# Attention with Wo centred and K in mid-slot, and the decay matrix taken over whole tiles

**Trace summary.** The page is one execution under the profiler, slowest core; times in us unless marked ns, Lnnn a source line. Parts: engine busy times, 40 slices in busy tenths (PEclk is TensorE's granted clock), DMA queues, the critical chain, the costliest instruction groups (busy, mean ns, idle before and its releaser), DMA issues.

```text
span 2090.4 us, 33652 instructions; the slowest of 8 cores (2076.8 to 2090.4 us)
## 1 busy us (share of the span) xinstructions
PE 1712.2 (82%) x11058; PEld 931.8 (45%) x11058; DVE 1407.8 (67%) x2286; ACT 1075.1 (51%) x1842; POOL 266.6 (13%) x393
## 2 busy tenths in 40 slices
PE   0426888888877777886079999999999999999997
PEld 0224555555544444553034444444444444444443
DVE  3314777777677767775058777777787787787784
ACT  2325666666667767774044444544544544544542
POOL 0001222222222222221000000000000000000000
PEclk9868898888888888997589999999999999999998
DMA  7156777777566666773920110110110110100100
GB/s 238 66 141 193 222 231 225 231 224 226 173 209 205 201 211 181 218 230 121 195 65 21 41 41 21 41 41 21 41 41 21 41 35 27 41 31 31 41 11 31
DMA packets 98874, 241.91 MB, mean 116 GB/s; under 512 B 8720, under 2 KB 50832, under 8 KB 94224
## 3 DMA queue, kind: packets, MB, share of 16 engines
q1 hardware_dynamic: 76480, 160.58, 25.2%
q0 software_dynamic: 22224, 79.18, 13.0%
HBM read 200.93 MB, written 42.47 MB: 116 GB/s over the span
## 4 chain that ended last, share of the span: by engine, by line
PE 60%; DVE 14%; ACT 10%; issue 8%; DMA 6%; DVEq 1%; POOL 1%; SPq 0%; ACTq 0%; POOLq 0%
PE F L745 21%; PE F1a L728 11%; PE F1b L728 11%; PE KO L654 6%; ACT s_wst L1175 2%; DMA s_b1x<-b 2%; PE TPa L711 2%; PE TPb L711 2%; DMA s_xin<-x 2%; PE KO L556 1%; PE F1a L732 1%; PE F1b L732 1%; ACT s_ksq L1155 1%; PE QBa L571 1%; DVE s_Ab L876 1%
## 5 line engine op out<-in xcount | busy, mean ns | idle before, releaser
L745 PE MATMUL F<-s_w2r,s_qhfm 128*128 128x512 fp8e4 x2048 | 464.6, 381 | 0.5 <-ACT s_qhfm L1314 0.5
L745 PEld LDWEIGHTS F<-s_w2r,s_qhfm 128*128 128x128 bf16 x2048 | 195.4, 98 | 214.3 <-issue 3.2
L728 PE MATMUL F1a<-s_w1r,s_qxfm 128*128 128x512 fp8e4 x1024 | 246.1, 384 | 5.0 <-ACT s_qxfm L1314 5.0
L728 PE MATMUL F1b<-s_w1r,s_qxfm 128*128 128x512 fp8e4 x1024 | 242.0, 379 | 0.0
L1324 ACT ACTIVATE s_gel<-F1a,s_c1col 128x1024 f16<-128x1024 f32 x64 | 71.0, 1110 | 197.9 <-PE F1a L732 197.9
L654 PE MATMUL KO<-s_wo,s_Yfm 128*128 128x512 bf16 x512 | 169.1, 504 | 3.7 <-ACT s_Yfm L1240 2.9
L1213 ACT ACTIVATE s_E<-s_E,s_ebias 128x128 f32<-128x128 f32 x512 | 156.2, 388 | 24.9 <-POOL s_E L462 24.7
L728 PEld LDWEIGHTS F1a<-s_w1r,s_qxfm 128*128 128x128 bf16 x1024 | 101.0, 99 | 128.9 <-issue 10.8
L728 PEld LDWEIGHTS F1b<-s_w1r,s_qxfm 128*128 128x128 bf16 x1024 | 98.8, 98 | 113.6
L1025 DVE TENSOR_REDUCE s_sm<-s_gel 128x1 f32<-128x4096 f16 x32 | 141.4, 4420 | 3.5
L1328 ACT ACTIVATE s_junk<-s_gel 128x1024 f16<-128x1024 f16 x128 | 135.3, 1057 | 11.7
(11 more groups left out here) (180 smaller groups left out, 3037.3 us busy)
## 6 DMA issues: line engine op xcount, KB each, us to landing
s_E<-lts SPq DMA_DIRECT2D x32, 1024.0 KB, 7.9
s_wst<-w1T POOLq DMA_DIRECT2D x64, 512.0 KB, 6.8
s_wst<-w2T POOLq DMA_DIRECT2D x64, 512.0 KB, 6.2
s_xin<-x SPq DMA_DIRECT2D x32, 512.0 KB, 6.8
s_Pb<-pts SPq DMA_DIRECT2D x64, 256.0 KB, 8.8
s_xres<-x SPq DMA_DIRECT2D x32, 512.0 KB, 4.5
x2s<-s_xres SPq DMA_DIRECT2D x32, 512.0 KB, 5.5
s_xq<-x2s SPq DMA_DIRECT2D x32, 512.0 KB, 4.1
```

The source lines that it names most:

```text
L728: i = e.matmul(F1[n % 2][:, half * 512:(half + 1) * 512], qxfm[c % 2][:, kc * 128:(kc + 1) * 128], w1r[:, lo:lo + 512], start=(kc == 0), s ...
L745: i = e.matmul(F2[:, eh * 512:(eh + 1) * 512], qhfm[:, kc * 128:(kc + 1) * 128], w2r[:, kc * D + eh * 512:kc * D + (eh + 1) * 512], start= ...
```

**Old kernel.**

| what | before |
|---|---|
| time, median of 3 runs | 2092.45 us (2089.63 to 2092.89) |
| time of the profiled execution | 2092.01 us |
| its span, slowest core (all: 2076.8 to 2090.4) | 2090.4 us |
| granted TensorE clock, by core | 0.913 to 0.916 of full speed |
| TensorE busy over the span | 1712.2 us (82%) |
| VectorE busy | 1407.8 us (67%) |
| ScalarE busy | 1075.1 us (51%) |
| GpSimd busy | 266.6 us (13%) |
| moved by DMA | 241.91 MB, mean 116 GB/s |
| 700 to 800 us: TensorE, VectorE, ScalarE, GpSimd busy | 77.55, 70.55, 68.28, 28.89 us |

**Computes.**

```python
def _layernorm(x, axis=-1, eps=1e-5):
    m = jnp.mean(x, axis=axis, keepdims=True)
    v = jnp.var(x, axis=axis, keepdims=True)
    return (x - m) / jnp.sqrt(v + eps)

# attention on x of 16 x 2048 x 1024, H = 16 heads of DK = 64
q, k, v = proj(Wq), proj(Wk), proj(Wv)
k = k / jnp.maximum(jnp.linalg.norm(k, axis=-1, keepdims=True), EPS)
k_bar = k.mean(axis=-1)
gamma = jax.nn.sigmoid(W_gamma * k_bar + b_gamma)
lam = jax.nn.sigmoid(W_lambda * k_bar + b_lambda)
rho = (1.0 - lam) * gamma
def step(S, inp):
    q_t, k_t, v_t, rho_t = inp
    r = rho_t[..., None, None]
    S = r * S + (1.0 - r) * jnp.einsum('bhv,bhk->bhvk', v_t, k_t)
    return (S, jnp.einsum('bhv,bhvk->bhk', q_t, S))
attention = jnp.einsum('btd,ed->bte', out, Wo)

# feed-forward: weights rounded to -1, 0, 1 by the mean of |w|, activations to 8 bits
scale = 1.0 / jnp.clip(jnp.mean(jnp.abs(w)), EPS, None)
weight_quant_fake = jnp.clip(jnp.round(w * scale), -1.0, 1.0) / scale

x = x + _layernorm(attention(_layernorm(x)))
x = x + _layernorm(ffn(_layernorm(x)))
```

**Patch.**

- The tiles of Wo lose the mean of each of their rows when they are cast to bf16: VectorE sums each tile's rows (centre_w), ScalarE adds the negative mean in the cast. The output projection then has zero mean over its 1,024 columns.
- The output projection is no longer copied to SBUF (fo, unload_o and ln_out_c go). VectorE takes its moments from KO in PSUM, and one scalar_tensor_tensor multiplies KO by the reciprocal deviation and adds x.
- GpSimd adds the token's bias to the masked decay matrix (one tensor_tensor over 128x2048); ScalarE takes the exponentials in two instructions of 128x1024.
- The output projection of chunk c is at the end of slot c, K's projection of chunk c+4 between the second half of the scores and the state update. The carried part of the attention output is issued ahead of the 16 matmuls within the chunk.
- The gate chain (norm, log, lr, rho) moves from the start of the even slot to the end of the slot before it. VectorE holds one slot's layer norm ahead of the scores.
- Of the 64 sum tiles VectorE takes every fourth instead of every second, ScalarE the rest. Five staging tiles instead of four, four output tiles instead of two. GpSimd issues the DMAs of a slot's tiles one slot later.
- The Pb rows lie in DRAM so that a partition reads one row of 4 KB instead of eight of 512 bytes. The broadcasts of E and Pb are issued apart.

```diff
         def mask(c):
             q.wait_ge(e_in[c % 3], 16 * (c // 3 + 1))
             L.done(q.affine_select(Eb[c % 3][:], Eb[c % 3][:], [[0, H], [1, CH]], ALU.is_ge, -1e30,
-                                   base=0, channel_multiplier=-1), mask_done)
+                                   base=0, channel_multiplier=-1), pool_step)
+            q.wait_ge(bias_ready, c // 2 + 1)
+            L.settle()
+            rows = Eb[c % 3][:].rearrange("p (h t) -> p h t", t=CH)
+            L.done(q.tensor_tensor(
+                rows, rows, ebias[(c // 2) % 2][:, (c % 2) * 16:(c % 2) * 16 + 16].rearrange(
+                    "p (h o) -> p h o", o=1).broadcast_to([128, H, CH]), ALU.add), mask_done)
...
-            if c + 2 < NTT:
+            for n in sum_at.get(c - 1, []):
+                next_tile(n)
+            for n in quant_at.get(c - 1, []):
+                put_tile(n)
+            if c % 2 and c + 2 < NTT:
+                mask(c + 2)
+            if c + 7 < NTT:
+                pow_in(c + 7)
+            if c % 2 == 0 and c + 2 < NTT:
                 mask(c + 2)
...
@@ tensor, slot c
             v_transposes(c)
             scores(c, 0)
-            if c:
-                o_proj(c - 1)
-            scores(c, 1)
             if i == 0 and p + 1 < NP:
                 gates(p + 1)
             if p + 1 < NP:
-                for k in range(2):
-                    qv_proj(p + 1, 4 * i + k)
-                    qn += 1
+                qv_proj(p + 1, 4 * i)
+            scores(c, 1)
+            if p + 1 < NP:
+                qv_proj(p + 1, 4 * i + 1)
+            if c + 4 < NTT:
+                k_proj(c + 4)
             if c + 6 < NTT:
                 in_transposes(c + 6)
             state_update(c)
-            if c + 4 < NTT:
-                k_proj(c + 4)
             y_out_(c)
             if p + 1 < NP:
                 for k in range(2, 4):
                     qv_proj(p + 1, 4 * i + k)
+            o_proj(c)
...
@@ vector
         def ln_out_a(c):
-            e.wait_ge(o_out, c + 1)
-            moments(fo, bns_o, mvo)
+            e.wait_ge(o_full, c + 1)
+            moments(KO, bns_o, mvo)
...
         def ln_out_b(c):
             e.wait_ge(r_out, c + 1)
-            L.done(e.scalar_tensor_tensor(smo[:, 2:3], mvo[:, 0:1], -1.0, smo[:, 1:2],
-                                          ALU.mult, ALU.mult), nmr_out)
+            e.wait_ge(xres_in[c % 2], 16 * (c // 2 + 1))
+            L.done(e.scalar_tensor_tensor(xres[c % 2][:], KO[:], smo[:, 1:2], xres[c % 2][:],
+                                          ALU.mult, ALU.add), x2_ready)
...
+        def centre_w(n):
+            col = absacc[:, n - 24:n - 23]
+            e.wait_ge(wst_in[n % 6], 16 * (n // 6 + 1))
+            step(e.tensor_reduce(col, stage_tile(n), AX.X, ALU.add))
+            L.settle()
+            L.done(e.tensor_scalar(col, col, -1.0 / D, None, ALU.mult), cen_ready)
...
@@ vector, slot c
+            if c >= 1:
+                ln_out_a(c - 1)
             if c < NTT:
                 decay_scores(c, 0)
+            if gating:
+                gate_om(p + 1)
+            if c >= 1:
+                ln_out_b(c - 1)
+            if c < NTT:
+                decay_scores(c, 1)
+            if gating:
+                gate_bias(p + 1)
+            if c < NTT:
                 weigh_v(c)
...
@@ scalar
+        def cast_centred(n):
+            e.wait_ge(cen_ready, n - 23)
+            L.done(e.activation(wsb[3][:, (n % 8) * D:(n % 8 + 1) * D], stage_tile(n), AF.Identity,
+                                bias=absacc[:, n - 24:n - 23]), wcast_s)
...
         def decay(c, half):
...
-            for h in range(8 * half, 8 * half + 8):
-                blk = Eb[c % 3][:, h * CH:(h + 1) * CH]
-                k = e.activation(blk, blk, AF.Exp, bias=ebias[p % 2][:, i * 16 + h:i * 16 + h + 1])
+            blk = Eb[c % 3][:, half * 1024:(half + 1) * 1024]
+            k = e.activation(blk, blk, AF.Exp)
...
-        def unload_o(c):
-            e.wait_ge(o_full, c + 1)
-            if c:
-                e.wait_ge(x2_ready, c)
-            L.done(e.copy(fo[:], KO[:]), o_out)
```

More of the change, by code:

```diff
@@ L190, in build_program @@
     wst_in = [sem("wst_in%d" % i) for i in range(6)]
-    fw_in = [sem("fw_in%d" % i) for i in range(4)]
-    wqo_st = [sem("wqo_st%d" % i) for i in range(2)]
+    fw_in = [sem("fw_in%d" % i) for i in range(5)]
+    wqo_st = [sem("wqo_st%d" % i) for i in range(4)]
     x_in = [sem("x_in%d" % i) for i in range(2)]
@@ L347, in store_gates, with spread_e @@
             q.dma_start(lt_d[p].rearrange("(r t) -> r t", t=CH), ltp[:, 0:CH]).then_inc(ltp_st, 16)
-            q.dma_start(pt_d[p], ltp[:, CH:2 * CH]).then_inc(ltp_st, 16)
-            q.wait_ge(ltp_st, 32 * (p + 1))
-        def spread(c):
+            for i in range(2):
+                q.dma_start(pt_d[p, i].rearrange("hp a t -> a hp t"),
+                            ltp[i * 16:(i + 1) * 16, CH:2 * CH]).then_inc(ltp_st, 16)
+            q.wait_ge(ltp_st, 48 * (p + 1))
+        def spread_e(c):
             p, i = c // 2, c % 2
@@ L375, in sync_program @@
         load_x(5)
+        load_x(6)
         store_gates(0)
-        spread(0)
-        spread(1)
-        load_x(6)
+        spread_e(0)
+        spread_p(0)
+        spread_e(1)
+        spread_p(1)
+        load_w(24, 32)
         load_x(7)
-        load_w(24, 32)
         load_x(8)
         for c in range(NTT + 1):
+            if 1 <= c and c + 8 < NTT:
+                load_x(c + 8)
             if c < NTT:
@@ L404, in sync_program @@
                 q.wait_ge(qv_full, 8 * NP)
-                for i in range(2):
-                    q.wait_ge(wqo_st[i], 32 * 16)
+                for i in range(4):
+                    q.wait_ge(wqo_st[i], 16 * 16)
                 for j in range(4):
@@ L484, in gpsimd_program @@
             if c == 1:
-                q.wait_ge(wcast_v, 16)
-                q.wait_ge(wcast_s, 16)
-                for k in range(4):
+                q.wait_ge(wcast_v, 12)
+                q.wait_ge(wcast_s, 20)
+                for k in range(5):
                     load_fw(k)
-            sums = sum_at.get(c, [])
-            quants = quant_at.get(c, [])
             if c >= 1:
@@ L631, in y_out_ @@
                 e.wait_ge(qp_ready, carried(c))
+            if not first:
+                for pc in range(8):
+                    e.matmul(AY[:, pc * 128:(pc + 1) * 128], Sbf[:, pc * 128:(pc + 1) * 128],
+                             Qp[:, pc * 128:(pc + 1) * 128], start=(pc % 4 == 0), stop=False)
             for pc in range(8):
-                if not first:
-                    e.matmul(AY[:, pc * 128:(pc + 1) * 128], Sbf[:, pc * 128:(pc + 1) * 128],
-                             Qp[:, pc * 128:(pc + 1) * 128], start=True, stop=False)
                 for hp in range(2):
@@ L640, in y_out_ @@
                                  kt[:, lo:lo + 64], Ab[:, h * 128:(h + 1) * 128],
-                                 start=first, stop=True)
+                                 start=first, stop=first or pc % 4 == 3)
             i.then_inc(y_full, 1)
@@ L985, in vector_program @@
                 add_state(c)
-            if c + 7 < NTT:
-                ln_in_a(c + 7)
-            if c >= 1:
-                ln_out_b(c - 1)
-            if c + 7 < NTT:
-                ln_in_b(c + 7)
-            if c == 0:
-                for n in range(24, 32, 2):
-                    cast_w(n)
             if c + 4 < NTT:
@@ L998, in vector_program @@
                     gate_max(p + 2)
+            if c + 7 < NTT:
+                ln_in_a(c + 7)
+            if i == 1 and c + 4 < NTT:
+                gate_z(p + 2)
+            if c + 7 < NTT:
+                ln_in_b(c + 7)
+            for n in quant_at.get(c, [])[:2]:
+                quant_tile(n)
+            if i == 1 and c + 4 < NTT:
+                gate_lr(p + 2)
             for n in quant_at.get(c, [])[2:]:
                 quant_tile(n)
-            for n in sum_at.get(c, [])[3:]:
-                if n % 2 == 0:
+            for n in sum_at.get(c, []):
+                if summed_by_vector(n):
                     sum_tile(n)
-            if c >= 1:
-                add_x(c - 1)
             if c == 13:
-                e.wait_ge(fw_abs_s, 32)
+                e.wait_ge(fw_abs_s, 48)
                 L.settle()
@@ L1254, in scalar_program @@
         unload_k(2)
+        gate_end(0)
         unload_k(3)
-        gate_end(0)
+        for pc in range(4):
+            unload_qv(0, pc)
         ln_in_c(6)
-        for pc in range(8):
+        gate_norm(1)
+        gate_log(1)
+        for pc in range(4, 8):
             unload_qv(0, pc)
+        gate_rho(1)
         decay(0, 0)
@@ L1264, in scalar_program, with weights @@
             last = p + 1 >= NP
-            if c < NTT and i == 0 and not last:
-                gate_norm(p + 1)
-                gate_log(p + 1)
-                gate_rho(p + 1)
-            if c + 1 < NTT:
-                decay(c + 1, 0)
```

(63 more changed lines are left out.)

159 lines of the change are left out of this document (72 added, 87 removed).

**Predicted.** A ring of handovers, no full engine, was taken to set the 26.4 us attention slot; at 22.6 us, 31 x 3.8 = 118 us less, minus some 5 for centring Wo: 2092 - 113, about 1978 us, range 1938 to 2020.

**After the run.** Faster: a run takes 1.6% less time than it did.

The changed kernel takes 2061.57 us where the kernel before takes 2092.67 (medians); the ratio is 0.9842, with a 95% interval of 0.9822 to 0.9862: a clear gain, but under 2%. That is 31 us less, where 1978 us had been forecast, 114 less. In some executions, one of the changed kernel's four among them (2181.4 us), the cores of one die are granted a lower clock (0.854 to 0.873 there, 0.915 to 0.918 on the other die) and the time is longer; the ratios, and the times given for the experiments, are of the executions without that. The profiled execution took 2057.24 us, on a span of 2055.3.

What follows compares the result with a forecast made beforehand.

Steps and rivals of the forecast that it cites:

- The busy times of the summing slots: Attention slots: forecast busy time a slot, TensorE 20.3 us, VectorE 17.5, ScalarE 14.4, GpSimd 8 to 12.
- the one to three times of the forecast: GpSimd's add over 128x2048, unpriced in any row, was put at one to three times the mask's 2.0 us.
- 2 us of handovers left: Attention slots: beside TensorE's 20.3 us of work only 2 us of handovers would remain, about 22.4 us a summing slot.
- The waits for ScalarE that the new order was to remove: Attention slots: TensorE waits for ScalarE's unloading of V and Yfm, 4.5 us a slot; it should then wait little.
- a little more where VectorE quantises: Rounding slots: slightly above the summing half's 22.4 us; 22.6 us was taken over all slots.
- the way to the other side: Gate rows, stores, broadcast, mask and longer add form one late chain delaying VectorE; 27 us a slot, 2110 us; slower 0.04.
- ScalarE's relief: Attention slots: 16 exponentials (4.9 us) become two passes (about 2.1), both fo passes (2.2) go, 1.25 weight tiles add 1.6; 14.4 left.

**Why the prediction was wrong.**

The forecast was 114 us less, and 31 were measured, in the forecast's direction. The forecast took every one of the 31 slots down from 26.4 to 22.6 us: 20.3 us of TensorE's work and some 2 us of handovers. On the slowest core they take 26.5. The summing slots (0 to 13, into which the sums of |w| are laid) became 15.3 us shorter in all and the rounding slots (14 to 29) 17.7 longer, so the gain that was measured is, in sum, the 22.2 us by which the first slot starts earlier and the 15.4 us behind slot 30, and the forecast had neither. Step by step:

**The busy times of the summing slots were right.** Over 300 to 400 us, at 4.02 slots, the changed kernel has TensorE busy 19.8 us a slot (20.3 was forecast), VectorE 17.5 (17.5), ScalarE 14.0 (14.4) and GpSimd 9.7 (8 to 12). The add takes 3.8 to 4.1 us in the mean, twice the mask's 2.0 and so within the one to three times of the forecast.

**"2 us of handovers left" was the step that failed, and most of all because the sum had no term for what GpSimd's add does to VectorE.** TensorE stands still for 5.1 us of a summing slot (24.9 less 19.8) and for 8.1 us of a rounding slot (27.95 at 212.84 busy us of 300); before it was 4.5 and 6.3 us. The waits for ScalarE that the new order was to remove are gone, and others came in their place. They are different ones in the two kinds of slot.

**In the rounding slots the add had a price for VectorE that the forecast put at nothing.** It counted the add as GpSimd's work alone and took "a little more where VectorE quantises". The rounding slots take 27.95 us, longer than before (26.84): 16 of them lost 17.7 us where some 61 less (16 x 3.8) had been forecast, the largest part of the missing gain. VectorE is busy 23.7 us of each instead of 19.3, because 4.3 us of standing still were added to four kinds of pass that do no more work than before: the two that round a tile of weights (s_wmk, s_wqo), the scaling of Q (s_Qp) and that of the state (s_Sm). These passes stand still while GpSimd works through the decay matrix: a pass of 0.69 us took 3.91 beside the add of 3.86. The new order in the slot lays GpSimd's select and add on these passes; before, the select fell mostly on VectorE's wait for K, on reductions of K and on the weighting of V, and these two kept their 1.22 us under it. With the add alone left out (and with it the token's bias) the kernel took 2030.1 us instead of 2061.6; with the select cut to one head as well, which leaves 15 heads unmasked, 2009.6, and all four kinds of pass were back at their old length. Two further selects in place of the add took as long as the add (ratio to the kernel before 0.9848 against 0.9842). That VectorE sets these slots was shown by itself: one rounding pass less a tile, which leaves out the clamp at -1, with GpSimd unchanged, took 2.6 us off each rounding slot, 3.0 in the mean of the cores (2017.2 us in all).

Which passes were held up is read from the trace: s_Qp and s_Sm, with two operands in SBUF, went from 1.22 and 0.69 us to 2.18 and 2.16, the two rounding passes, tensor_scalar instructions, from 0.69 and 0.70 to 0.86 and 1.00, while the weighting of V, which reads PSUM and SBUF, kept 1.22 us, and so did the reductions. Why the ones stand still and the others do not, no run shows.

**The standing still is not the whole miss.** Without any long GpSimd pass a rounding slot takes 25.6 us, so the standing still makes 2.4 of the 5.3 us that it is above 22.6. The 3 us that are left are handovers: in that kernel TensorE still waits 50.2 us of 300 for VectorE's multiplied scores, some 4.3 a slot. VectorE comes to them only after the rounding passes and the layer norm of the chunk before. That this order is what keeps the slot above 22.6 us is argued from the timeline, not shown.

**In the summing slots the wait moved to K's projection.** TensorE does 19.8 us of work in 24.9. K's projection, moved to mid-slot, waits for KO to be freed by VectorE's addition of x, 24.2 us in seven of the 13 summing slots, and then runs at 440 ns a matmul instead of 380. The chain of waits shows one such case (start us, length, what):

```profile
339.60 6.72 DMA pts<-s_ltp
346.50 9.85 DMA s_E<-lts
...
356.54 2.01 POOL s_E L475
...
358.69 0.10 POOL s_E L480
...
362.26 0.55 POOL s_smo L510
...
362.98 1.29 DVE s_xres L823
...
364.79 1.49 PE KO L570 x3
```

The gate rows are stored and broadcast, GpSimd selects and adds, and only then, in its order, takes the power of one column that the layer norm needs; VectorE adds x after it, and TensorE starts K after that. This is close to the way to the other side that the forecast had named, with a chance of 0.04: gate rows, broadcast, mask and add as one chain that holds up the layer norm read from KO. There it was to run over ScalarE and to give slots of 27 us; here it runs through GpSimd's own order of work and the slots stay below those of before. Leaving the add out removes this wait but gains nothing there (364.3 us for the first 14 slots against 357.0, in the mean of the cores 356.9 against 352.4): ScalarE, whose sums of weight tiles stand ahead of the unloading of Yfm, then waits for the tiles' DMAs, 35.7 us from 165 to 489 us (8.5 with the add), and TensorE waits 36.2 us for Yfm (9.6). So what sets the length of the summing slots is read from the waits and stays open; how they would run with both waits gone was not tried. The first slot, in which the tiles of Wo are centred, became 7.7 us longer (33.4 against 25.7); some 5 had been forecast.

**ScalarE's relief was right in size and worth nothing.** With the 16 exponentials back on ScalarE and no add, all else as changed, the kernel computes the same and took 2031.7 us: as fast as with neither, and 30 faster than the changed one. ScalarE was busy 65% of the rounding slots even so. The add on GpSimd with two passes on ScalarE, one of the parts that the change is named for, makes the kernel slower. What the centring, the moments from KO and the new order are worth one by one was not tried.

**What was not forecast at all is most of the measured gain.** The first slot begins 22.2 us earlier, since the load of the seventh chunk's x no longer stands behind the first broadcasts in SyncE's queue; with that line alone moved in the kernel before, the first slot began 22.5 us earlier and the ratio was 0.9898, 21 us. The line belongs to the change, but neither the list of changes nor the cut of the diff shows it, and the forecast looked at slots alone. Another 15.4 us come after slot 30. From slot 30 to the last store of x2 it is 33.8 us instead of 41.6, with no copy and no second pass over the projected output; with the load alone moved it is still 40.7, so these 8 us belong to the rest of the change. The store and the broadcast of the feed-forward rows behind it are 7.3 us shorter, but that is not shown to be the change's doing: with the load alone moved they are 5.9 us shorter too, and the broadcast takes 28.9 to 37.6 us on the eight cores of the kernel before and 27.7 to 34.2 on those of the changed one.

**What to carry to other kernels.**

Before work is moved to GpSimd, look at what VectorE does in that very stretch: here the move took 4.3 us a rounding slot from four kinds of VectorE pass between SBUF tiles, none from the weighting of V and the reductions, and the busy table showed it as VectorE work (23.7 us a slot instead of 19.3). Sum each kind of slot by itself: here the summing slots came out as forecast in busy time and the rounding slots, at 85% of VectorE, did not. When a wait is taken away, ask which one stands next, and do not book it as gained: TensorE's waits changed their owner here and kept their size. And read what a diff does to the first and last microseconds: a load issued behind broadcasts in one queue was worth more here than all that was done to the slots.

**What the runs showed of the hardware that was not expected.**

- A GpSimd select with one input holds VectorE up as a two-input add does: beside two selects in place of the add the rounding passes took 1.00 and 0.96 us in the mean, beside the add 1.00 and 0.86, with neither 0.70.
- The wait goes both ways: a select that started 0.18 us into a pass of VectorE's that scales Q took 2.90 us, where the 32 selects of the kernel before took 1.99 to 2.02. With three selects in a row the second took 2.55 us in the mean.
- Tiny VectorE instructions pay too: s_smi, a scalar_tensor_tensor of one column with its operands in SBUF, took 0.65 us in the mean from 600 to 900 us in the changed kernel and 0.16 in the kernel before; started under a select it took 1.88.
- VectorE instructions with one operand in PSUM and one in SBUF did not slow down: the weighting of V took 1.22 us in the kernel before in all six slots in which it started under the select, and 1.21 in the changed kernel where it lay under the select for 1.13 us; the addition to the state kept its 0.69 us under the select or the add six times.
- The low TensorE clock went along with the wait. The output projection fell from 501 to 395 ns a matmul once TensorE no longer waited ahead of it, and K's projection rose from 380 to 440 once it did. In the case shown above TensorE stood still for 5.65 us before K's projection; its granted clock was 1.00 before that and 0.50 all through the projection (length, busy time with instructions of TensorE, its loads, VectorE, ScalarE, GpSimd, then granted clock, DMA share, GB/s):

```profile
356.00:359.00 3.00, 2.11 (x24) 1.74 (x24) 0.74 (x2) 0.00 (x0) 2.32 (x2) 1.00 0.56 183
359.00:364.80 5.80, 0.15 (x3) 0.14 (x3) 1.82 (x3) 2.41 (x4) 5.80 (x6) 0.88 0.81 296
364.80:370.20 5.40, 5.40 (x13) 1.97 (x13) 5.29 (x5) 0.56 (x1) 5.25 (x4) 0.50 0.96 319
```
